# A gated cross-attention kernel: the remainder of the convolution moves ahead of the attention output, k's transposes change bank, the count runs in one pass, and VectorE and GpSimd work in another order

## The diff under test

TensorE: the remainder's products (conv_last) run right after blocks 0 and 1, ahead of the attention output and of block 2; k's transposes go to bank 4 in place of bank 7 and wait for v's copy in place of the low part of gated; v's projection runs ahead of the transposes of the normalized x (qn). The count's matrices rank and u become fp32r. The four semaphores of the masks become one, and scores wait for fewer. ScalarE copies the remainder earlier, o's transpose later, and extends q behind gated's copy. VectorE multiplies the remainder and block 2 ahead of o's variance, sums block 0 ahead of the gate product with o's rstd, and makes ve2 ahead of nmu2. GpSimd's rotary waits for the gate product. rank is loaded through a spare part of x2.

```diff
...
@@ -81,7 +81,8 @@
 
 
-        const = sb("const", C_COLS)
+        const = sb("const", C_COLS - P)
+        rank = stack.enter_context(nc.sbuf_tensor("rank", [P, P], F32R))
         w_all_p = parts("w_all", CH, PROJ)
         w_out_p = parts("w_out", CH, L)
@@ -115,7 +116,7 @@
         z = sb("z", L)
         ad = sb("ad", RH)
-        u = sb("u", 2, RH)
+        u = stack.enter_context(nc.sbuf_tensor("u", [P, 2, RH], F32R))
         th = sb("th", RH)
         th1 = sb("th1", RH)
@@ -164,7 +165,6 @@
         ident = const[:, C_ID:C_ID + P]
         mask = const[:, C_MASK:C_MASK + P]
-        rank = const[:, C_RANK:C_RANK + P]
 
 
...
@@ -204,7 +205,10 @@
 
         mul_done = [sem(f"mul_done{i}") for i in range(CH)]
-        mask_done = [sem(f"mask_done{i}") for i in range(CH)]
+        masked = sem("masked")
+
+        def mask_count(r, h1):
+            return CH * (h1 - 1) + r + 1
         y_low, gatedT_ready = sem("y_low"), sem("gatedT_ready")
         sum_done = [sem(f"sum_done{i}") for i in range(CH)]
@@ -361,9 +365,7 @@
                 def attention_output():
 
-                    for r in range(CH):
-                        eng.wait_ge(mask_done[r], h)
-                    eng.wait_ge(v_copied, h)
+                    eng.wait_ge(masked, mask_count(CH - 1, h))
                     for c in range(CH):
                         for r in range(CH):
@@ -373,13 +375,11 @@
                 def scores():
 
-                    eng.wait_ge(qeT_sb, h + 1)
                     eng.wait_ge(keT_sb, h + 1)
-                    if h != LAST - 1:
-                        eng.wait_ge(gate_ready, h + 1)
+                    if h == LAST - 1:
+                        eng.wait_ge(v_copied, h + 1)
                     if front:
                         eng.wait_ge(x2_ready, h + 2)
-                    eng.wait_ge(v_copied, h + 1)
                     for c in range(CH):
                         for r in range(CH):
@@ -435,10 +435,12 @@
                 if back:
                     eng.wait_ge(z_ready, h + 1)
-                    if can_wait(h):
-                        eng.wait_ge(keT_sb, h)
+                    if h == 0:
+                        eng.wait_ge(logit_low, 1)
+                    elif h == 1:
+                        eng.wait_ge(y_conv, h)
                     else:
-                        eng.wait_ge(logit_low, 1)
+                        eng.wait_ge(gatedT_ready, h - 1)
                     transpose4(bank[7], lambda c: z[:, c * P:(c + 1) * P], zT_ps)
                 if front:
@@ -453,6 +455,12 @@
                         eng.wait_ge(mul_done[3], h + 1)
                     conv(p, 1, h + 1)
+                if front and h != -1:
+                    if can_wait(h):
+                        eng.wait_ge(masked, mask_count(0, h))
+                    else:
+                        eng.wait_ge(x2_ready, h + 1)
+                    conv_last(p, h + 1)
                 if tail:
                     attention_output()
@@ -460,25 +468,21 @@
                     eng.wait_ge(mul_done[0], h + 2)
                     conv(p, 2, h + 1)
+                if h == -1:
+                    conv_last(p, h + 1)
                 if tail:
                     eng.wait_ge(oT_sb, h)
                     output(h - 1, (1, 2))
                     closing_output(h)
-                if front:
-                    if can_wait(h):
-                        eng.wait_ge(mask_done[0], h)
-                    elif can_wait(h + 1):
-                        eng.wait_ge(x2_ready, h + 1)
-                    conv_last(p, h + 1)
                 if back:
                     if h == 0:
                     eng.wait_ge(y_high, h + 1)
                     if can_wait(h):
-                        eng.wait_ge(mask_done[3], h)
+                        eng.wait_ge(masked, mask_count(3, h))
                     project(bank[3], yT_p, w_all_p, 0, DK, q_ps, y_low, h + 1, passes=(0, 1))
                     if can_wait(h - 1):
@@ -491,16 +495,16 @@
                     eng.wait_ge(u_ready, h + 1)
                     eng.wait_ge(qk_copied, h + 1)
-                    nc.tensor.matmul(bank[6][:, 0:RH], rank, u[:, 0, :], start=True, stop=True).then_inc(cnt_ps, 1)
+                    nc.tensor.matmul(bank[6][:, 0:RH], rank[:, :], u[:, 0, :], start=True, stop=True).then_inc(cnt_ps, 1)
+                if back:
+                    if can_wait(h):
+                        eng.wait_ge(o_gated, h)
+                    project(bank[4], yT_p, w_all_p, V0, DV, v_ps, y_low, h + 1)
                 if pre and h != -1:
                     eng.wait_ge(qn_ready, h + 3)
                         eng.wait_ge(mul_last, h + 2)
                     transpose4(bank[2], lambda c: qn[:, c * P:(c + 1) * P], qT_ps)
-                if back:
-                    if can_wait(h):
-                        eng.wait_ge(o_gated, h)
-                    project(bank[4], yT_p, w_all_p, V0, DV, v_ps, y_low, h + 1)
                 if tail and back and h != LAST - 1:
                     turn_gated(h)
@@ -510,7 +514,7 @@
                 elif back:
                     if can_wait(h):
-                        eng.wait_ge(mask_done[2], h)
+                        eng.wait_ge(masked, mask_count(2, h))
                     if h == 0:
                         eng.wait_ge(g_low, 1)
@@ -525,9 +529,8 @@
                     eng.wait_ge(qke_ready, h + 1)
                     transpose4(bank[3], lambda c: qke[:, 4 * c:4 * c + 4, :, :], qeT_ps)
-                    if tail:
-                        eng.wait_ge(gatedT_ready, h)
-                    transpose4(bank[7], lambda c: qke[:, RH + 4 * c:RH + 4 * c + 4, :, :], keT_ps)
+                    eng.wait_ge(v_copied, h + 1)
+                    transpose4(bank[4], lambda c: qke[:, RH + 4 * c:RH + 4 * c + 4, :, :], keT_ps)
                 if tail and back and h != LAST - 1:
                     if h == 1:
@@ -539,7 +542,7 @@
         @block.scalar
         def _(eng):
-            eng.dma_start(const[:, :], consts[:, 0:C_COLS]).then_inc(s_consts, 16)
+            eng.dma_start(const[:, :], consts[:, 0:C_RANK]).then_inc(s_consts, 16)
             eng.dma_start(prep[:, :], consts[:, C_CENTRE:C_END]).then_inc(s_prep, 16)
             eng.dma_start(router[:, :, :], router_w.rearrange("h v r -> (h v) r").rearrange("(c p) r -> p c r", p=P)
@@ -570,6 +573,22 @@
                 eng.activation(dst[:, :, 0:ROW], psum, ACT.Copy)
                 eng.activation(dst[:, :, ROW:EXT], psum[:, :, 0:EXT - ROW], ACT.Copy).then_inc(done, 1)
+
+            def extend_q(p, h):
+
+                eng.wait_ge(qT_ps, h + 3)
+                if can_wait(h + 1):
+                    eng.wait_ge(mul_last, h + 1)
+                    eng.wait_ge(mul_done[CH - 1], h + 1)
+                extend(qx[:, p, :, :], bank[0 if h == -1 else 2], qx_ready)
+
+            def copy_remainder(h):
+
+                eng.wait_ge(conv_last_ps, h + 2)
+                if can_wait(h + 1):
+                    eng.wait_ge(mul_last, h + 1)
+                eng.activation(y_last[:, :, :], bank[2][:, CH * HALF:2 * CH * HALF].rearrange("p (c n) -> p c n", c=CH),
+                               ACT.Copy).then_inc(last_copied, 1)
 
             def kv_round(p, c, h2):
@@ -609,16 +628,12 @@
                 if pre:
                     kv_round(p, 0, h + 2)
+                if front and back:
+                    copy_remainder(h)
                 if first_step:
                     eng.dma_start(wv_t[:, :, :], Wv_t.rearrange("(c p) n -> p c n", p=P)).then_inc(s_wv, 16)
                     eng.wait_ge(raw_d, 1)
                     eng.activation(toep[:, 0, 0, :], toep_raw, ACT.Copy).then_inc(toep_high, 1)
-                if tail:
-                    eng.wait_ge(oT_ps, h)
-                    if can_wait(h - 1):
-                        eng.wait_ge(o_ps, h - 1)
-                    eng.activation(oT[:, :, :], bank[4][:, :].rearrange("p (c n) -> p c n", c=CH), ACT.Copy
-                                   ).then_inc(oT_sb, 1)
                 if pre:
                     kv_round(p, 1, h + 2)
@@ -634,17 +649,19 @@
                     eng.activation(y_raw[:, :, :], y_raw[:, :, :], ACT.Silu).then_inc(y_ready, 1)
                 if tail:
+                    eng.wait_ge(oT_ps, h)
+                    if can_wait(h - 1):
+                        eng.wait_ge(o_ps, h - 1)
+                    eng.activation(oT[:, :, :], bank[4][:, :].rearrange("p (c n) -> p c n", c=CH), ACT.Copy
+                                   ).then_inc(oT_sb, 1)
+                if tail:
                     eng.wait_ge(o_ps, h)
                     if can_wait(h - 1):
                     eng.activation(o_sq[:, :, :], bank[4][:, :].rearrange("p (a n) -> p a n", n=HDV), ACT.Square
                                    ).then_inc(o_squared, 1)
-                if front:
-                    eng.wait_ge(conv_last_ps, h + 2)
-                    if can_wait(h + 1):
-                        eng.wait_ge(mul_last, h + 1)
```

(44 more changed lines are left out.)

## What the kernel has to compute

```python
def xattn(k, v, q, taps, D):            # k = v = ctx, q = layernorm(x), 32 heads of 8 rows
    kv = einsum('bhil,bhjl->bijhl', k, v)
    y = irfft(rfft(kv, n=2 * L) * rfft(taps, n=2 * L), n=2 * L)[..., :L]
    return einsum('bijhl,bhil->bjhl', y + kv * D, q)

def ffn(x):                             # 16 heads, q and k 16 wide, v 32 wide
    x = silu(x_prev * conv_w[:, 0] + x * conv_w[:, 1])
    q, k, v, g = silu(x @ Wq), x @ Wk, x @ Wv, x @ Wg
    q, k = rotary(q), rotary(k)
    scores = softmax(v @ router_w)      # two ways per head
    onehot = one_hot(argmax(scores)); count = cumsum(onehot)
    q_exp = q * scores * onehot / count; k_exp = k * onehot
    qk = tril(q_exp @ k_exp.T * HDK ** -0.5)
    o = qk @ v
    o = (o - mean(o)) / sqrt(var(o) + 1e-5)     # per head
    return (silu(g) * o) @ Wout

x = x + tanh(g_xattn) * xattn(ctx, ctx, layernorm(x), ...)
x = x + tanh(g_ffn) * ffn(layernorm(x))
```

## Baseline

| | |
|---|---|
| time, median of 3 | 870.25 us (868.47 to 871.56) |
| profiled execution's own time | 869.11 us |
| its span | 867.3 us |
| TensorE busy | 826.6 us (95%) |
| VectorE busy | 732.8 us (84%) |
| GpSimd busy | 639.5 us (74%) |
| ScalarE busy | 438.2 us (51%) |
| TensorE share of the chain that ended last | 88% |
| granted TensorE clock, 400 to 600 us | 1.00 |
| z's transposes on TensorE, two steps | start at 424.14 and 449.36 us |
| block 2's nine products | start at 427.98, the next group at 430.16 |
| the remainder's eight products | 430.51 to 431.59 |
| the count, and the group behind it | start at 437.33 and 437.47; that group's four transposes until the next start at 437.86 |
| o's variance ready (o_ve), power of it on GpSimd | 432.15 + 0.17; 432.40 + 2.91 |
| gate product times rstd on VectorE | 436.19 + 1.69 |
| signed copy on VectorE | 443.48 + 0.68 |

### One profiled run, no edit

How to read it: one execution, slowest core, us unless ns; L and a number is a source line. 1 busy time by engine, 2 the same in 40 slices (tenths; PEclk the granted TensorE clock), 3 DMA queues, 4 the chain that set the end, 5 groups by cost and what they waited for, 6 DMA issues and landing times.

```text
span 867.3 us, 17266 instructions
## 1 busy us (share of the span) xinstructions
PE 826.6 (95%) x6208; PEld 691.5 (80%) x6208; DVE 732.8 (84%) x1494; ACT 438.2 (51%) x942; POOL 639.5 (74%) x577
## 2 busy tenths in 40 slices
PE   2889999999999999999999999999999999999976
PEld 2767888888888888888888888888888888888864
DVE  4897889898888989988888898888889888888943
ACT  3554555554555555455555545555554555545331
POOL 5668778778777877877787788778778877877311
PEclk9798999999999999999999999999999999999998
DMA  7401221122222112222211222221122222201001
GB/s 218 173 1 56 68 68 32 38 66 69 68 68 68 38 33 66 68 68 69 67 44 28 65 68 68 68 68 48 25 63 68 68 68 68 55 23 41 14 13 25
DMA packets 26676, 51.78 MB, mean 60 GB/s; under 512 B 3232, under 2 KB 4640, under 8 KB 26592
## 3 DMA queue, kind: packets, MB, share of 16 engines
q1 hardware_dynamic: 22320, 46.19, 19.5%
q10 hardware_dynamic: 4272, 4.48, 1.6%
HBM read 42.12 MB, written 8.55 MB: 58 GB/s over the span
## 4 chain that ended last, share of the span: by engine, by line
PE 88%; issue 2%; DVE 1%; POOL 1%; ACT 0%; POOLq 0%; DVEq 0%; ACTq 0%
PE bank L333 40%; PE bank L304 25%; PE bank L285 10%; PE bank L370 4%; PE bank L386 4%; PE bank L317 2%; PE bank L293 2%; PE bank L320 1%; PE bank L432 1%; PE bank L494 0%; POOL o_rstd L770 0%; POOL rstd L770 0%; DVE att L919 0%; DVE y_raw L915 0%; POOLq L68 0%
## 5 line engine op out<-in xcount | busy, mean ns | idle before, releaser
L304 PE MATMUL bank<-kv_pair,toep 128*128 128x512 f32 x960 | 245.5, 402 | 0.6 <-DVE z_terms L905 0.6
L304 PEld LDWEIGHTS bank<-kv_pair,toep 128*128 128x128 f32 x960 | 175.8, 190 | 40.6 <-DVE z_terms L905 6.8
L764 POOL TENSOR_TENSOR kv_pair<-kv,kv_pair 128x576 fp32r<-128x576 f32 x126 | 178.1, 1424 | 6.8 <-ACT kv_pair L580 3.5
L755 POOL TENSOR_TENSOR kv<-kx 128x512 f32<-128x512 f32 x128 | 160.4, 1253 | 6.2 <-DMA kx<-in_ctx 3.9
L915 DVE TENSOR_REDUCE y_raw<-z_terms 128x128 f32<-128x1024 f32 x128 | 149.3, 1205 | 0.0
L770 POOL TENSOR_TENSOR o_rstd<-o_ve,minus_half 128x16 f32<-128x16 f32 x31 | 90.2, 2909 | 68.9 <-DVE o_ve L1030 54.6
L770 POOL TENSOR_TENSOR rstd<-ve,minus_half 128x1 f32<-128x1 f32 x64 | 39.1, 611 | 120.4 <-DVE ve L1106 117.5
L333 PE MATMUL bank<-w_all_high,yT_high 128*128 128x512 f32 (+2 forms) x512 | 119.6, 355 | 0.0
L333 PE MATMUL bank<-w_all_low,yT_high 128*128 128x512 f32 (+2 forms) x512 | 111.8, 341 | 0.0
L333 PE MATMUL bank<-w_all_high,yT_low 128*128 128x512 f32 (+2 forms) x512 | 106.0, 339 | 0.0
L580 ACT ACTIVATE kv_pair<-kv 128x576 fp32r<-128x576 f32 x128 | 87.3, 683 | 20.2 <-POOL kv L758 19.2
(11 more groups left out here) (120 smaller groups left out, 1518.8 us busy)
## 6 DMA issues: line engine op xcount, KB each, us to landing
toep<-taps_dram SPq DMA_DIRECT2D x31, 512.0 KB, 7.0
kx<-in_ctx SPq DMA_DIRECT2D x32, 384.0 KB, 7.5
x_in<-in_x SPq DMA_DIRECT2D x32, 256.0 KB
out_x<-out_sb SPq DMA_DIRECT2D x32, 256.0 KB
wv_t<-in_L_ffn_Wv ACTq DMA_DIRECT2D x1, 1024.0 KB, 8.7
w_g<-in_L_ffn_Wg ACTq DMA_DIRECT2D x1, 1024.0 KB, 7.6
w_out<-in_L_ffn_Wout ACTq DMA_DIRECT2D x1, 1024.0 KB, 11.9
w_qk<-in_L_ffn_Wq ACTq DMA_DIRECT2D x1, 512.0 KB, 4.2
```

What stands on the lines that cost most here:

```text
L304: ins = nc.tensor.matmul(bank[lc % 2][:, :], toep[:, 1 - p, a, (lc - mc) * P:(lc - mc + 1) * P], kv_p[b][:, 1 - p, mc, 0:FULL], start=(mc ...
L755: eng.tensor_tensor(view(kv[:, c % 2, 0:FULL], [[ROW, NROT], [1, ROW]]), view(kx[:, p, c, 0:ROW], [[0, NROT], [1, ROW]]), view(kx[:, p, c, ...
L764: eng.tensor_tensor(kv_p[1][:, p, c, :], kv[:, c % 2, :], kv_p[0][:, p, c, :].bitcast(F32), ALU.subtract).then_inc(kv_ready[c], 1)
```

## Timing with the edit

Run time went down by 1.7%.

The changed kernel takes 854.15 us (median of 4, 853.2 to 855.04) against 869.41 us: a ratio of 0.9826, 95% interval 0.9806 to 0.9846, so it is 1.7% faster. Its profiled execution spans 853.2 us where the one before spanned 867.3.

What follows compares the result with a forecast made beforehand. The prediction took TensorE, 95% busy, to bound the kernel, so only shortening its own sequence counts. Its three terms summed to 0.44 us per step, times some 30 steps 13 us: forecast 857 us, range 850 to 867.

Steps and rivals of the forecast that it cites:

- a hidden wait of TensorE for VectorE's masks: TensorE before the attention output: stands about 0.25 us for the masks; the remainder's eight products (1.08 us) cover it.
- k's wait for the low part of gated: TensorE's eight transposes of q and k (0.93 us): k's wait goes in bank 4, about 0.12 us.
- The count: TensorE's fp32 count: two passes, 0.14 us before the next group; one pass saves an estimated 0.07.
- What moves elsewhere is covered: Other engines: o's variance about 1.4 us later on VectorE, power near 436.7, rotary's end near 442.5, all seemingly covered.
- the rotary would come too late for the signed copy: Strongest counter-case, GpSimd: rotary some 0.6 us too late, signed copy and transposes wait, kernel 875 us; chance of slower 0.07.
- The gate product and the rotary: VectorE's gate product: less than its 1.69 us without the rotary beside it, ending near 438 or before.
- The ends change little: Kernel's start and end, outside the repeated steps: they change little; no size given.
- some 30 equal steps: Whole kernel: 0.44 us saved per step, times some 30 steps, gives 13 us.

## Afterwards

### Why the prediction was right, and where it was not

The forecast was 857 us, 850 to 867; the kernel takes 854.15 us, before 869.41.

**Main cause: a hidden wait of TensorE for VectorE's masks** (the four products of scores and causal mask that the attention output needs). The prediction read it from starts: nine products of the convolution took 2.42 us where the same nine took 2.18 elsewhere, and the attention output began 0.25 us after the last mask. With the remainder's eight products in between they take 2.17 us, and the attention output starts 1.1 us after the last mask. That it was the masks' wait, and no cost of starting an attention output, shows in the remainder: it takes 1.09 us until the next group before, ahead of a projection, and 1.09 after, ahead of the attention output. 0.25 us times 28 steady steps is 7 us of the 12.6 that the steady part gained. What the new order saves, without the one-pass count and without the new bank for k, was measured together: 857.94 us against 868.58, ratio 0.9875, a step of 24.89 in place of 25.22 us. Those 0.33 us are, within a hundredth, the masks' wait (0.25) and a second one, k's transposes for the low part of gated (0.13), less 0.04 at qn's transposes, which now stand ahead of another group. The Trainium skill (Perfetto Trace Analysis, opening note) says that matmul busy time is a bad metric for how close a kernel is to its roofline, because matmuls are pipelined. This case agrees that the busy share misleads, since TensorE's busy share went from 95% to 96% while a step lost 0.45 us.

**k's wait for the low part of gated.** The prediction put it at 0.12 us a step and credited the new bank with removing it. The size was right: the eight transposes of q and k take 0.79 us in place of 0.92. The credit was not the bank's alone: with the new order and k back in the old bank they still take 0.79 us, because VectorE makes the low part 0.4 us before they start. Either part takes this wait away. The bank alone, in the old order, brought the step from 25.22 to 25.13 us and the kernel from 868.09 to 867.37, a gain of 0.1 to 2.4 us by its interval.

**The count.** The prediction expected 0.07 us a step from one pass in place of two; the time from the count to the next group fell by 0.11, so this term was mis-sized. The idea that one part's saving counts by itself failed more: the one-pass count alone left the kernel where it was (869.63 against 868.09, ratio 1.0009, interval 0.9993 to 1.0025), since k's transposes then waited 0.09 us longer for VectorE. In the old step TensorE waited for VectorE at both ends of one stretch of VectorE's work, from the masks to the low part of gated: 20.61 us before, 20.64 with the one-pass count. VectorE stopped in it once, for y from ScalarE, ahead of the count. So a saving of TensorE behind that stop only lengthened its wait at the stretch's end. In the new order the stretch no longer ends in a wait, and without the one-pass count and the new bank the step is 0.13 us longer (24.89 against 24.77), 0.11 of it at the count.

**What moves elsewhere is covered.** True of the whole change, but the prediction named the wrong place of danger. It feared that the rotary would come too late for the signed copy (VectorE's product of q and k with u, ahead of their transposes). The rotary takes 3.93 us now, in place of 4.64, and ends at 431.27 (429.98 + 1.29):

```profile
429.98 1.29 POOL L832 TENSOR_TENSOR qke<-rot_a,rot_b 128x512 f32<-128x512 f32 x1
```

The signed copy starts at 431.66 and ends at 433.01, 0.9 us ahead of the transposes. The exposed chain is the other one: o's variance, its power on GpSimd, the power for x's statistics behind it, qn. With only the remainder moved, and the other engines' lists left as they were, the kernel takes 891.13 us against 868.09, 2.6% slower, as qn comes late; with the whole change but qn's transposes ahead of v's projection again it takes 890.59 us. The prediction did not speak of that swap; without it the kernel loses 36 us.

**The gate product and the rotary.** The prediction said the gate product would be shorter once the rotary no longer ran beside it. It is, 0.69 us in place of 1.69, but not through the new wait: without that wait the kernel takes 854.14 us and the product 0.69 us as well, because VectorE's new order starts the product 0.44 us ahead of the rotary. What this microsecond of VectorE is worth was not measured by itself. It is one of three terms behind the fall of VectorE's stretch from the masks to the low part of gated from 20.61 to 19.59 us, beside 0.73 us less of waiting for y and 0.67 us more at the signed copy, and the shorter stretch is what takes k's wait away when k stays in its old bank. So work off VectorE did shorten TensorE's step there, by the 0.13 us that the prediction gave to the bank.

**The ends change little.** In sum yes (1.5 us of 14.1 in the profiled executions), but by two movements that the prediction had not seen: 4.2 us less up to the third z's transposes, 3.1 us more after the last. Of the first, 1.8 us lie ahead of the first z at 38.7 us, and cannot be given to the change: with only k's bank moved the first z comes at 38.5 us too. The next two steps took 52.1 to 53.7 us in the four kernels with the new order and 55.7 to 57.0 in the four with the old one. The prediction took some 30 equal steps; there are 28 and the two ends.

What stays open: how much of the new order's gain beyond the masks' wait each move on ScalarE and VectorE brings by itself. They release each other, and the step cannot be taken apart at every seam; nor was the one-pass count tried together with the new bank in the old order. Why the bank alone saves 0.09 us a step where its transposes save 0.13 is open too.

### What to carry to other kernels

An engine that shows no idle time can still wait in every step; compare starts of like groups (nine products in 2.42 us here, in 2.17 there) and hold them against the end of what they wait for. Work that fills such a gap must bring its followers' lists along: moved alone it lost 2.6%, with ScalarE, VectorE and v's projection in step the kernel gained 1.7%. Before a small saving is counted, look at the next wait on the same engine: if it ends a stretch of another engine that the saving does not shorten (20.6 us of VectorE here), the saving turns into waiting.

### What the runs showed of the hardware

**VectorE's products of two operands from SBUF waited for GpSimd's products, whole.** Before, the gate product started at 436.19 while the rotary's first instruction ran from 435.79 to 437.33; it ended at 437.88, 0.55 us after that, and 1.69 us long. In the changed kernel the signed copy starts at 431.66 beside this row of GpSimd

```profile
431.23 1.23 POOL L774 TENSOR_TENSOR kv<-kx 128x512 f32<-128x512 f32 x1
```

which ends at 432.46; the copy ends at 433.01, again 0.55 us later, 1.35 us long where it was 0.68 before. All 24 steps between 200 and 800 us show the same, before for the gate product and after for the signed copy: it ends 0.55 or 0.56 us after GpSimd's instruction. VectorE's sums (1.2 us each) kept their length beside GpSimd's instructions. And not every instruction of GpSimd holds VectorE up: in the changed kernel the gate product starts at 426.50 beside GpSimd's power of one column

```profile
426.44 0.55 POOL L789 TENSOR_TENSOR rstd<-ve,minus_half 128x1 f32<-128x1 f32 x1
```

and takes 0.69 us, ending 0.2 us after it. The Trainium skill (SBUF — State Buffer, Terms) calls the ports that the two engines share exclusive, "held for the full instruction"; the two long products agree, the one beside the power does not. The GPSIMD Engine Reference of the Trainium skill (Specifications) names contention with VectorE's instructions in a two-port mode or with two SBUF inputs; these are of the latter kind, and the sums, with one input, fit it too.

**In the profiled execution after, the stretch behind the last z ran longer at the lower clock.** Busy time and granted TensorE clock in its first 20 us, before:

```profile
827.00:837.00 10.00, 6.82 (x71) 6.07 (x64) 5.54 (x12) 4.13 (x10) 0.00 (x0) 0.83 0.11 28
837.00:847.00 10.00, 7.67 (x65) 6.29 (x66) 5.28 (x12) 2.20 (x7) 2.91 (x1) 1.00 0.00 0
```

and in the changed kernel (window; busy us of TensorE, its weight loads, VectorE, ScalarE, GpSimd; clock; DMA share; GB/s):

```profile
810.00:820.00 10.00, 6.30 (x58) 5.80 (x58) 5.55 (x12) 3.49 (x8) 0.00 (x0) 0.71 0.11 26
820.00:830.00 10.00, 7.37 (x32) 6.06 (x32) 3.78 (x9) 2.50 (x8) 2.91 (x1) 0.78 0.00 0
```

A granted clock of 0.71 and 0.78 is a mixture of its two levels, 2.4 and 1.2 GHz: (1 - 0.71) x 2 x 10 + (1 - 0.78) x 2 x 10 is about 10 us at the lower one, before about 3.4, and from the last z to the end it took 3.1 us more. In the first window TensorE stood 1.97 us for the masks and 1.73 us for o's transpose, before 2.17 and 0.71. v's first four products of the closing step took 1.89 us in place of 1.17. All four kernels with the new order have the longer end (42.9 to 43.4 us), and so has the one with the one-pass count alone (43.0 us, clock 0.70 and 0.79), though TensorE stands in it for the same waits as before (2.17 and 0.69 us); those with the remainder or the bank alone do not (40.2 and 40.1 us). That the change causes it is not shown: only one execution of each kernel was profiled, and the mean clock of a whole execution varies for one and the same kernel, from 0.977 to 0.986 before and from 0.981 to 0.986 after, where the time goes with it (855.04 and 853.2 us).
